# Linear attention with folded value weights and gates made once, and experts run batch by batch with rows accumulated in DRAM

**Profile.** The page is one execution under the profiler, slowest core; times in us unless marked ns, Lnnn a source line. Parts: engine busy times, 40 slices in busy tenths (PEclk is TensorE's granted clock), DMA queues, the critical chain, the costliest instruction groups (busy, mean ns, idle before and its releaser), DMA issues. The chain is left out here.

```text
span 2073.5 us, 38265 instructions
## 1 busy us (share of the span) xinstructions
PE 1665.5 (80%) x13589; PEld 1193.2 (58%) x13589; DVE 1240.1 (60%) x3682; ACT 1090.7 (53%) x2758; POOL 854.6 (41%) x630
## 2 busy tenths in 40 slices
PE   6999998789998955888887789998856746858685
PEld 5888886466666633334544466666644535647464
DVE  2554543787777724555773787777726874545554
ACT  3656664677778722566543677888722102324232
POOL 1322322776666511223443866666504660321002
PEclk9999999999999986999876999999978877969888
DMA  4000000011111100000000111111100000000001
GB/s 193 1 1 1 1 1 1 22 29 30 24 28 29 27 5 1 1 1 2 1 2 1 27 24 29 25 29 31 25 6 0 1 1 0 21 21 1 1 6 56
DMA packets 31082, 36.55 MB, mean 18 GB/s; under 512 B 19120, under 2 KB 21168, under 8 KB 30512
## 3 DMA queue, kind: packets, MB, share of 16 engines
q1 hardware_dynamic: 29872, 32.01, 5.9%
q0 software_dynamic: 1024, 2.10, 0.3%
HBM read 12.08 MB, written 3.15 MB: 7 GB/s over the span
## 5 line engine op out<-in xcount | busy, mean ns | idle before, releaser
L965 ACT ACTIVATE arena<-ps 128x512 f32<-128x512 f32 (+4 forms) x702 | 377.1, 595 | 305.0 <-PE ps L321 122.8
L1200 ACT ACTIVATE arena<-ps 128x320 f32<-128x320 f32 (+4 forms) x256 | 132.2, 561 | 133.0 <-PE ps L679 130.6
L1100 ACT ACTIVATE arena<-arena,g_small 128x128 f32<-128x128 f32 x512 | 199.1, 404 | 0.5
L1550 DVE CUSTOM_DVE_ANT_0 arena<-ps,consts,g_ss 128x128 f32<-128x128 f32 x512 | 145.5, 346 | 78.9 <-PE ps L485 77.3
L321 PE MATMUL ps<-consts,arena 128*128 128x128 f32 x400 | 82.1, 351 | 136.8 <-DVE arena L1433 60.4
L2079 POOL TENSOR_TENSOR arena<-arena,consts 128x512 f32<-128x512 f32 (+1 forms) x64 | 93.5, 1461 | 191.2 <-ACT arena L1200 191.2
L2100 POOL TENSOR_TENSOR arena<-arena 128x512 f32<-128x512 f32 x64 | 82.2, 1284 | 181.7 <-DVE arena L1558 181.7
L321 PEld LDWEIGHTS ps<-consts,arena 128*128 128x128 f32 x400 | 57.8, 178 | 166.9 <-DVE arena L1433 65.4
L679 PE MATMUL ps<-arena 32*128 32x160 f32 (+4 forms) x1024 | 119.8, 461 | 21.3 <-ACT arena L1200 10.8
L1557 DVE TENSOR_TENSOR arena<-ps,tabs 128x512 f32<-128x512 f32 x128 | 87.6, 685 | 51.5 <-ACT arena L1069 44.8
L679 PEld LDWEIGHTS ps<-arena 32*128 32x128 f32 x1024 | 60.8, 210 | 87.4 <-ACT arena L1200 55.3
(11 more groups left out here) (253 smaller groups left out, 4262.3 us busy)
## 6 DMA issues: line engine op xcount, KB each, us to landing
arena<-arena SPq DMA_DIRECT2D x112, 128.0 KB, 2.3
weights<-in_w SPq DMA_DIRECT2D x1, 5069.0 KB, 24.2
weights<-in_w SPq DMA_DIRECT2D x1, 2052.0 KB, 12.7
arena<-Y SPq DMA_DIRECT2D x16, 128.0 KB
arena<-Y SPq DMA_DIRECT2D x16, 127.0 KB
consts<-in_c SPq DMA_DIRECT2D x1, 1278.0 KB, 8.8
out<-X SPq DMA_DIRECT2D x1, 1024.0 KB, 5.1
sorted_rows<-arena,e_idx POOLq DMA_INDIRECT x32
```

The source lines that it names most:

```text
L965: copy = lambda o, i: act.activation(o, i, ACT.Copy)
L1100: last = act.activation(g_p[:, n % 2, 4 * hf + i, :], g_sc[:, 4 * hf + i, :], ACT.Exp, scale=-1.0, bias=g_mn[:, h:h + 1], accum_out=g_rs[: ...
L1200: act.activation(b_p[:, U % 2, 2 * gp:2 * gp + 2, at:at + n], ps[:, b:b + 2, 0:n], ACT.Exp, scale=float(HD) ** -0.5).then_inc(s.b_exp, 1)
L1550: last = dve.tensor_tensor_reduce(g_sc[:, 4 * hf + i, :], ps[:, 4 + hf, i * P:(i + 1) * P], C("mask_f" if n % NT else "mask_f0"), g_ss[:, ...
```

**Old kernel.**

| what | value |
| --- | --- |
| time, median of 3 runs | 2083.44 us (2080.21 to 2089.17) |
| time of the profiled execution | 2075.68 us |
| its span | 2073.5 us |
| PE, DVE, ACT, POOL busy over the span | 80%, 60%, 53%, 41% |
| from 60 to 340 us (linear attention): PE, DVE, ACT, POOL busy | 276.21, 138.66, 170.53, 83.30 of 280.00 us |
| granted TensorE clock there | 0.99 |
| from 1760 to 1880 us: granted clock | 0.83 |
| in the 32 units of an expert stage: from one down product to the next | 1.75 us |

**Reference program.**

```python
x = L0_attn_a_x
x = x + _L0_attn_a_ref(_layernorm(x), ...)      # 1 linear attention
x = x + _L0_ffn_ref(_layernorm(x), ...)         # 2 windows, two layers
x = x + _L0_attn_b_ref(_layernorm(x), ...)      # 3 small heads
x = x + _L0_ffn_ref(_layernorm(x), ...)         # 4 windows
x = x + _L1_attn_a_ref(_layernorm(x), ...)      # 5 head attention
x = x + _L1_ffn_ref(_layernorm(x), ...)         # 6 experts
x = x + _L1_attn_b_ref(_layernorm(x), ...)      # 7 full attention
x = x + _L1_ffn_ref(_layernorm(x), ...)         # 8 experts

def _L0_attn_a_ref(x, Wq, Wk, Wv, Wg, bg, Wo, qk_gain):   # H=8 heads, chunks of C=64 rows
    q, k, v = heads(x @ Wq.T), heads(x @ Wk.T), heads(x @ Wv.T)
    g = sigmoid(x @ Wg.T + bg)
    q = _rms_norm(q) * qk_gain
    k = _rms_norm(k)
    y_in = softmax(mask(q k^T / sqrt(DK))) @ v           # inside a chunk
    gamma = exp(sum(log(g)))                             # one per chunk and head
    y_cross = q @ state; state = state * gamma + k^T v   # over the chunks, in order
    return merge(y_in + y_cross) @ Wo.T

def _L1_ffn_ref(x, Ws, bs, W1, b1, W2, b2):              # E=8 experts
    logits = xf @ Ws.T + bs
    probs = softmax(logits)
    routes = argmax(probs); pmax = max(probs)
    xf = xf * pmax[:, None]
    perm = argsort(routes, stable=True)
    xs, rs = xf[perm], routes[perm]
    h = relu(einsum('td,edf->etf', xs, W1) + b1[:, None, :])
    y = einsum('etf,efd->etd', h, W2) + b2[:, None, :]
    return y[rs, arange(n)]                              # rows stay in sorted order
```

**Modification.** Linear attention: the product `Wv_h^T Wo_h` is made once for each of the 8 heads (`fold_weights`, two halves of four heads), so that the projection of the values uses the product, and `mix` gives output rows that are added up in PSUM over the heads; the turned result, its copy on ScalarE (`keep_y`) and the product with `Wo` (`out_rows`) are gone. `mix` is now ten matmuls of 128 columns where it was four of 512, 384, 256 and 128. The layer norms of all four batches, all gates (`gates`) and all decays (three matmuls and a few additions on VectorE, `spans`) are made ahead of the first head. Values get a PSUM bank of their own.

Experts: the preparation goes batch by batch, that of batches 2 and 3 in between the units. The layer norm is applied on ScalarE. The bias rows are gathered from DRAM into `e_acc` by 16 indirect DMAs, in place of the transposes and products with the one-hot routes. `X` is copied to DRAM ahead (to the scratch tensor, in stage 8 to the output itself), and the 16 indirect DMAs that place the rows add to what lies there; stage 6 reads the sum back into `X` in four pieces, one for each batch, for which the next stage's norm waits, and stage 8 needs no read-back, addition or store.

Windows: the shifted copies of `Y` are made by 11 DMAs for each group of four tiles, issued tile by tile, where it was three for the group.

```diff
             def linear_attention():
...
+                def fold_weights(half):
+                    for k in range(4):
+                        h = 4 * half + k
+                        last = tr(ps[:, 3, k * P:(k + 1) * P], W("a_qkv", 2048 + h * P, 2048 + (h + 1) * P), ident)
+                    last.then_inc(s.a_wT_ps, 1)
+                    pe.wait_ge(s.a_wT, half + 1)
+                    need(pe, s.a_vo, half)
+                    for k in range(4):
+                        h = 4 * half + k
+                        last = mm(ps[:, 4, k * P:(k + 1) * P], a_wT[:, k, :], W("a_wo", h * P, (h + 1) * P),
+                                  start=True, stop=True)
+                    last.then_inc(s.a_vo_ps, 1)
+
+                def turn_x(z):
                     pe.wait_ge(gs.ln, z + 1)
...
+                    need(pe, s.a_xT, z - 1)
+                    transposes(7 - z % 2, lambda j: Y[:, NT * z + j, :]).then_inc(s.a_xT_ps, 1)
+
+                def gates():
+                    pe.wait_ge(s.a_xT, NB)
+                    for i in range(TT):
+                        last = mm(ps[:, 5, i * HA:(i + 1) * HA], a_xT[:, i // NT, i % NT * P:(i % NT + 1) * P], W("a_wg"),
                                   start=True, stop=True)
                     last.then_inc(s.a_gate_ps, 1)
...
+                def decays():
+                    pe.wait_ge(s.a_decay, 1)
+                    for k, name in enumerate(("half0", "ones", "cross")):
+                        last = mm(ps[:, 5, P * k + P:P * k + 2 * P], C(name), a_gate, start=True, stop=True)
                     last.then_inc(s.a_gsum, 1)
...
                     z, h = n // HA, n % HA
-                    need(pe, s.a_kT, n)
+                    need(pe, s.a_vin, n)
+                    pe.wait_ge(s.a_vo, h // 4 + 1)
                     for j in range(NT):
-                        last = mm(ps[:, 2, j * P:(j + 1) * P], a_xT[:, z % 2, j * P:(j + 1) * P],
-                                  W("a_qkv", 2048 + h * P, 2048 + (h + 1) * P), start=True, stop=True)
+                        last = mm(ps[:, 7, j * P:(j + 1) * P], a_xT[:, z, j * P:(j + 1) * P],
+                                  a_vo[:, h, :], start=True, stop=True)
...
                 def mix(n):
+                    z, h = n // HA, n % HA
                     pe.wait_ge(s.a_pT, n + 1)
                     pe.wait_ge(s.a_cross, n + 1)
                     pe.wait_ge(s.a_vin, n + 1)
-                    need(pe, s.a_yT, n)
-                    pe.wait_ge(s.a_xT, begun(n, -4))
-                    pe.wait_ge(s.a_gate_in, begun(n, -3))
-                    pe.wait_ge(s.a_gamma, begun(n, -2))
-                    for i in range(NT):
-                        last = mm(ps[:, 6, i * P:], a_v[:, n % 4, i, :], a_mt[:, n % 2, i, 0:(NT - i) * P],
-                                  start=i == 0, stop=i == NT - 1, skip_group_check=True)
-                    last.then_inc(s.a_y, 1)
-
-                def out_rows(n):
-                    z, h = n // HA, n % HA
-                    pe.wait_ge(s.a_yT, n + 1)
                     if h == 0:
                         need(pe, s.a_add, z)
-                    for j in range(NT):
-                        last = mm(ps[:, 7, j * P:(j + 1) * P], a_yT[:, n % 2, j * P:(j + 1) * P],
-                                  W("a_wo", 128 * h, 128 * h + 128), start=h == 0 and j == 0, stop=h == HA - 1,
-                                  skip_group_check=True)
-                    last.then_inc(s.a_wo, 1)
+                    for i in range(NT):
+                        for j in range(i, NT):
+                            last = mm(ps[:, 6, j * P:(j + 1) * P], a_mt[:, n % 2, i, (j - i) * P:(j - i + 1) * P],
+                                      a_v[:, n % 4, i, :], start=h == i == j == 0, stop=h == HA - 1,
+                                      skip_group_check=True)
+                    last.then_inc(s.a_y, 1)
...
+                    if t == -4:
+                        turn_x(0)
+                    if t == -2:
+                        for z in range(1, NB):
+                            turn_x(z)
+                        gates()
+                    if -3 <= t < -1:
+                        fold_weights(t + 3)
                     if head(t + 2):
                         project_v(t + 2)
...
+                    if t == -1:
+                        decays()
...
             def experts(k):
...
+                b, n = NB * k, E * NB
+
+                def turned(c):
+                    pe.wait_ge(es.e_ln, b + c + 1)
+                    need(pe, es.e_xT_in, b + c)
+                    transposes(0, lambda j: e_xl[:, NT * c + j, :]).then_inc(es.e_xT_ps, 1)
+
+                def logits(c):
+                    pe.wait_ge(es.e_xT_in, b + c + 1)
+                    need(pe, es.e_shift, b + c)
+                    if c >= 2:
+                        pe.wait_ge(es.e_rank_in, b + c - 1)
                     for j in range(NT):
...
+                        last = mm(ps[:, 2, E * j:E * j + E], e_xT[:, j * P:(j + 1) * P], W("e_ws"), start=True, stop=True)
+                    last.then_inc(es.e_lg_ps, 1)
+
+                def routed(c):
+                    pe.wait_ge(es.e_probs, b + c + 1)
+                    need(pe, es.e_xsT_in, b + c)
+                    transposes(1, lambda j: e_xl[:, NT * c + j, :]).then_inc(es.e_xsT_ps, 1)
+
+                def ranks(c):
+                    oh = e_oh[:, NT * c:NT * c + NT, :].rearrange("p i e -> p (i e)")
+                    need(pe, es.e_rank_in, b + c)
+                    pe.wait_ge(es.e_shift, b + min(c + 2, NB))
+                    mm(ps[:, 2, 64:96], C("before"), oh, start=True, stop=True)
+                    mm(ps[:, 2, 96:128], C("ones"), oh, start=True, stop=True).then_inc(es.e_rank_ps, 1)
                 def up(q):
                     e, c = q % E, q // E
...
+                    if e == 0:
+                        pe.wait_ge(es.e_xsT_in, b + c + 1)
+                    need(pe, es.e_relu, n * k + q - 1)
+                    mm(ps[:, 4 + q % 2, :], W("e_w1", 128 * e, 128 * e + 128), e_xs[:, c, :],
                        start=True, stop=True).then_inc(es.e_up, 1)
                 def down(q):
...
+                    e, c = q % E, q // E
                     pe.wait_ge(es.e_relu, n * k + q + 1)
...
+                    need(pe, es.e_acc_in, (n - 1) * k + q - 1)
                     for j in range(NT):
                         last = mm(ps[:, 6 + q % 2, j * P:(j + 1) * P], e_h[:, q % 2, j * P:(j + 1) * P],
                                   W("e_w2", 128 * e, 128 * e + 128), start=True, stop=True)
                     last.then_inc(es.e_down, 1)
+                turned(0)
+                logits(0)
+                turned(1)
+                logits(1)
+                routed(0)
                 for q in range(n + 1):
                     if q < n:
                         up(q)
                     if q:
                         down(q - 1)
+                    if q in (0, 3):
+                        turned(2 + q // 3)
+                    if q in (1, 4):
+                        logits(2 + q // 4)
+                    if q in (0, 3, 6, 9):
+                        ranks(q // 3)
+                    if q in (2, 10, 18):
+                        routed(1 + q // E)
...
-                def keep_y(n):
-                    act.wait_ge(s.a_y, n + 1)
-                    need(act, s.a_wo, n - 1)
-                    copy(a_yT[:, n % 2, :], ps[:, 6, :]).then_inc(s.a_yT, 1)
+                def fold_weights(half):
+                    act.wait_ge(s.a_wT_ps, half + 1)
+                    need(act, s.a_vo_ps, half)
+                    copy(a_wT, ps[:, 3, :].rearrange("p (h d) -> p h d", h=4)).then_inc(s.a_wT, 1)
+                    act.wait_ge(s.a_vo_ps, half + 1)
+                    copy(a_vo[:, 4 * half:4 * half + 4, :], ps[:, 4, :].rearrange("p (h d) -> p h d", h=4))\
+                        .then_inc(s.a_vo, 1)
...
             def experts(k):
...
+                b, n = NB * k, E * NB
+
+                def norm(c):
+                    act.wait_ge(es.e_nm, b + c + 1)
+                    for i in range(NT * c, NT * c + NT):
+                        last = act.activation(e_xl[:, i, :], X[:, i, :], ACT.Identity,
+                                              scale=e_rstd[:, i:i + 1], bias=e_nm[:, i:i + 1])
+                    last.then_inc(es.e_ln, 1)
+
+                def keep_xT(c):
+                    act.wait_ge(es.e_xT_ps, b + c + 1)
+                    need(act, es.e_lg_ps, b + c)
+                    copy(e_xT[:, :], ps[:, 0, :]).then_inc(es.e_xT_in, 1)
+
+                def exps(c):
+                    act.wait_ge(es.e_shift, b + c + 1)
+                    act.activation(e_ex[:, NT * c:NT * c + NT, :], e_lg[:, NT * c:NT * c + NT, :], ACT.Exp)\
+                        .then_inc(es.e_expd, 1)
+
+                def keep_routed(c):
+                    act.wait_ge(es.e_xsT_ps, b + c + 1)
```

(249 more changed lines are left out.)

249 lines of the change are left out of this document (71 added, 178 removed).

**Predicted.** Linear attention was taken as bound by TensorE, busy 276 of 280 us. Terms of 38 + 18 + 14 + 5 = 75 us off 2083 gave 2008 us, range 1975 to 2045 us.

**After the run.** Change in run time: -3.8%.

The changed kernel takes 2004.96 us (median; 1996.98 to 2007.03) against 2082.05 us before: a ratio of 0.9617, 95% interval 0.9580 to 0.9653, or 77 us less. The profiled execution took 2003.13 us with a span of 2001.3 us. That of before (2075.68 us, span 2073.5 us) was quicker than any of the kernel's timed runs, so the spans differ by 72 us only.

What follows compares the result with a forecast made beforehand.

Steps and rivals of the forecast that it cites:

- the linear attention: First stage: output-weight product removed, gates and decays shrunk, less folding and a longer start; 38 us off.
- the windows: Window stages: should not move, as the shifted copies have steps to spare.
- the experts' units: Stages 6 and 8: first unit about 20 us sooner, 10 to 11 given back; 9 us a stage, 18 for two.
- their tails: After the last unit: stage 8 loses read-back, addition and store, some 14 us; stage 6 gains about 5 us.
- the four terms: Linear attention 38 us, expert stages 18, end of stage 8 14, end of stage 6 5; sum 75 us off.
- the worth of the product with the output weights: Linear attention: the removed product saves 33.9 us, while the mix group of 74.8 us stays within some 8 us.
- the chain from projection to norm: Linear attention: this chain takes over as the limit, the case for the high end of the range, 2045 us.
- gates and decays that stand between the batches no longer: Linear attention: small gate and decay matmuls, one of three groups 9.2 us, shrink to almost nothing, with their waits.
- The start: Linear attention: folding and a slightly longer start together cost some 5 us.
- the copies have steps to spare: Window stages: shifted copies of Y have slack, so the stages should not move.
- The prediction's fear that the small DMAs on the same queue would hold back the values: Window stages: SyncE's queue delays 64 tiles at over 1 us each; with slow row DMAs, about 2100 us; slower 0.03.
- The fear that they would be several times slower: Expert stages: accumulating row DMAs run several times slower than plain ones; with held-back window values, about 2100 us.

**Why the time was as predicted, and why two steps under it were not.**

The forecast was 2008 us, and the kernel takes 2004.96. The sum came out right by luck: by the traces two errors of about 15 us cancelled, 38 us forecast for the linear attention against 23.5, and nothing forecast for the windows against 15.2. The two smaller errors (the experts' units 8 us better, their tails 4 us worse) partly cancelled as well: the four terms come to 79.6 us in the traces against 75, and the small heads and all the rest took 7.4 us of it back.

The main cause of the 77 us is the sum of three independent parts, each measured alone against the kernel before: the experts by batch take 42.5 us off, the linear attention 28.8 us, and the shifted copies of the window stages 14.3 us. The ratios multiply to 0.960, where all together measure 0.9617 (0.9580 to 0.9653). In medians the parts add up to 85.6 us, so each is known to some microseconds only.

**Linear attention, 38 us forecast: too much.** The step that failed is the worth of the product with the output weights. Its busy time of 33.9 us, less 8 us for the shorter matmuls of the mix, was counted in full, as TensorE was busy for 276 of 280 us. The stage ended 23.5 us sooner by the traces; alone it took 28.8 us off the median (25 to 32 by the interval), which is short of 38 too. A head takes 9.07 us now and 9.33 to 9.34 before, some 0.26 us less or 8 us over 32 heads, where 26 us were forecast. Of the 0.90 us by which that product really moved what follows, 0.42 us came back as a wait of the scores for ScalarE: squares, keys and probabilities are made one after another there, and the product had stood over that chain. Another 0.21 us went in three groups of matmuls (values, scores, mix) that take 0.07 us longer each from one start to the next. Making the squares behind the copies of keys and probabilities took this wait away and put another in its place: the step became 9.19 us, held by squares, sums, root and norm in a row, as the squares then start 1.6 us after the projection has ended and not at once. So with either order of ScalarE's work a loop across the engines is longer than the 8.65 us (9.07 less 0.42) that TensorE's groups need without the wait, and the busy share hid that. The prediction named the chain from projection to norm as what could take over; in the changed kernel it ends 1.73 us before it is needed, and it is ScalarE's copies that bind. The other term, gates and decays that stand between the batches no longer, was right, with 17 us left for it in the sum (38, less 33.9, plus 8 and 5): from head to head, batch changes included, it was 9.95 us before and is 9.13 us, which leaves some 17 us for them beside the 8 us of the heads. The start costs 4.2 us more (first sums at 28.1 us, 23.9 before), near the 5 us that were set against it.

**Window stages, no change forecast: too little.** The step that failed is "the copies have steps to spare". That holds for all groups but the last of each stage, where no tiles are left to work on: there the norm waited 6.4 us for a copy of 127 partitions that moved at 13 to 20 GB/s, while one of 128 partitions moved at 170 to 198 GB/s. Issued tile by tile in 11 small DMAs for four tiles, where it was three, most of it has passed before the last tile; the two tails became 8.4 and 6.8 us shorter, and the part alone measured 14.3 us. Of what the two tails gained beyond the two waits, 1.6 us is one group of output matmuls: in each of the three traces with the wait (the kernel before, and those with only the experts or only the linear attention changed) one of two such groups took 4.53 to 4.55 us at a granted clock of 0.63 and the other 2.94 us (clock 1.00), and in the four without the wait both took 2.94 us. So the slow group goes with the longer pause, in one tail or the other; why in that one is not shown. The prediction's fear that the small DMAs on the same queue would hold back the values did not come true: the exponentials took 353.5 us in window stage 1 before and after, and 355.6 and 356.1 us in window stage 2.

**Experts before and in the units, 18 us forecast, 26 us measured in the traces.** The mechanism was right: the first addition comes 27.1 us into the stage where it came at 46.7, and it does wait for gathers that stand behind all four roots. The deferred work costs less than the 10 to 11 us a stage that were set aside for it: from the first to the last addition it is 62.0 us where it was 54.5, which is 7.5 us. With the gathers of batch 0 issued ahead of the fourth root, the first addition came at 21.2 us, but the last one only 3.3 and 4.5 us sooner in the two stages: from there on the chain of waits runs mostly through TensorE, with 40% of the 120 us around stage 6 in the two products of the units alone.

**Tails of the expert stages, 19 us forecast, 14.6 us measured** (4.0 and 10.6). Read-back, addition and store are gone from the end as said. The loss is in the row DMAs that add: GpSimd spends 1.55 us on each where it spent 0.96 us, and one lands 3.31 us after it where it was 2.24 us, four of them in a row at each end, which makes some 3.4 us of the 14 that were forecast for the end of stage 8. The fear that they would be several times slower was not borne out.

**What to carry to other kernels.**

On an engine that reads 99% busy, a block of work that is taken out is worth its busy time only down to the next loop across the engines: before counting a removed block in full, find in the timeline what ran on the other engines while it ran, and whether the next instruction can start without it. Measure each part of a change alone, as a sum that comes out right can hide two errors. Look at the last group of every pipelined stage by itself, since a slow transfer that steady work covers stands open there. And a queue that serves in order should have its early consumer's work ahead of work that waits for a late producer.

**What the runs showed of the hardware that was not expected.**

A copy between partitions over 127 partitions moved at a tenth of the rate of one over 128 that was as large per partition: 13 to 20 GB/s against 170 to 198 GB/s. A third, tiny DMA behind it then held the issuing queue for 6.59 us where such an issue takes 0.59 to 0.87 us elsewhere. An indirect DMA of 128 rows of 512 bytes that adds in DRAM costs GpSimd 1.55 us instead of 0.96 us. The untouched small heads took 297.8 us in the profiled execution of the kernel before, and 302.4 to 302.6 us in those of the six other kernels.
